# Two sums for the scatters and paired scan additions in a two-layer SSM and expert kernel

### What is the reference?

```
def step(h, inp):                      # the scan, state 16 per feature
    h = dA_t * h + dBx_t
    y_t = einsum('bdn,bn->bd', h, C_t)
...
xn = _layernorm(x)
x = x + ssm(xn) + ffn(xn)              # y + xn*D ; shared + sum over experts of mlp_e(xn) * weight
```

### What does the change do?

The scatters of even tiles add into `sum0_d[0]`, which starts with the layer's input and the shared expert, and those of odd tiles into a second array that is cleared at the start; a scatter waits for the last one into the same array. Two units (both halves of the features) are added into `y` by one transfer, and the unit results have three buffers of two units instead of four of one. A gather is begun six tiles ahead of the tick's tile instead of four. At the end both arrays are loaded, and TensorE sums the odd array and the transposed `y` in one accumulation, with products by the identity.

```diff
-    sum_d = [nc.dram_tensor(f"sum_d{l}", (T + P, D), F32).ap() for l in range(2)]
+    sum0_d = [nc.dram_tensor(f"sum0_{k}", (T + P, D), F32).ap() for k in range(2)]
+    sum1_d = nc.dram_tensor("sum1", (T + P, D), F32).ap()
...
+        for to in (sum1_d, sum0_d[1]):
+            sp.dma_start(to.rearrange("(t p) d -> p t d", p=P), yo[:, 0:1, :].to_broadcast([P, TT + 1, D])).then_inc(cleared, 16)
+        sp.dma_start(sum0_d[0][T:, :], yo[:, 0, :]).then_inc(cleared, 16)
...
-        h4 = xnT[:, :, :].rearrange("p k (b t) -> p (k b) t", t=LB)
+        h_pair = [xnT[:, k, :].rearrange("p (h t) -> p h t", t=LB) for k in range(KD)]
+        h_pair.append(areaB[:, 2 * LB:4 * LB].rearrange("p (h t) -> p h t", t=LB))
...
-                    v.wait_ge(b_full, u // 2 + 1)
-                    if u > 3:
-                        v.wait_ge(y_added[u % 4], 16 * (u // 4))
+                    v.wait_ge(b_full, pair + 1)
+                    if hf == 0 and pair > 2:
+                        v.wait_ge(y_added[(pair - 3) % 2], 16 * ((pair - 3) // 2 + 1))
...
-        def add_scan(pool, u):
-            n, hf, at = unit_views(u)
-            pool.wait_ge(hc_ready, u + 1)
-            nc.gpsimd.dma_start(y[:, hf, at], h4[:, u % 4, :], accum_op=ALU.add).then_inc(y_added[u % 4], 16)
+        def add_scan(pool, pair):
+            n, hf, at = unit_views(2 * pair)
+            pool.wait_ge(hc_ready, 2 * pair + 2)
+            if pair > 1:
+                pool.wait_ge(y_added[pair % 2], 16 * (pair // 2))
+            nc.gpsimd.dma_start(y[:, :, at], h_pair[pair % 3], accum_op=ALU.add).then_inc(y_added[pair % 2], 16)
+        def scatter_add(pool, q):
+            pool.wait_ge(s.y_ready, q + 1)
+            if q > 1:
+                pool.wait_ge(s.added[q % 2], 16 * (q // 2))
+                pool.sem_inc(s.yo_free, 1)
+            nc.gpsimd.indirect_dma_start(sum0_d[q % 2], bass.IndirectOffsetOnAxis(ap=to_i[:, q:q + 1], axis=0),
+                                         yo[:, q % 5, :], None, compute_op=ALU.add).then_inc(s.added[q % 2], 16)
...
-            for q in range(5):
+            for q in range(6):
                 gather(pool, q)
...
-            for t in range(TICKS0 + UNIT):
+            for t in range(TICKS0 + 1):
                 q, part = divmod(t, TILE)
-                if part == 0 and 5 <= q + 4 < NT0:
-                    gather(pool, q + 4)
+                if t and t % (2 * UNIT) == 0:
+                    add_scan(pool, t // (2 * UNIT) - 1)
+                if part == 0 and q + 6 < NT0:
+                    gather(pool, q + 6)
                 if part == 2 and 1 <= q <= NT0:
-                    scatter_add(pool, 0, q - 1)
-                u = t // UNIT - 1
-                if t % UNIT == 0 and u >= 0:
-                    add_scan(pool, u)
+                    scatter_add(pool, q - 1)
...
-            sp.wait_ge(s.added, 16 * NT0)
+            for k in range(2):
+                sp.wait_ge(s.added[k], 16 * (NT0 // 2))
             for b in range(NB):
                 rows = slice(4 * b, 4 * b + 4)
-                sp.dma_start(x0[:, rows, :], sum_d[0][b * L:(b + 1) * L, :].rearrange("(t p) d -> p t d", p=P)).then_inc(x_back[b], 16)
+                for to, src in zip((odd_sum, x0), sum0_d[::-1]):
+                    sp.dma_start(to[:, rows, :], src[b * L:(b + 1) * L, :].rearrange("(t p) d -> p t d", p=P)).then_inc(x_back[b], 16)
...
+                if t % 4 == 0:
+                    pe.wait_ge(x_back[t // 4], 32)
+                nc.tensor.matmul(bank[:, XB + t % 4, 0:D], ident[:, :], odd_sum[:, t, :], start=True, stop=False)
                 for hf in range(2):
-                    last = nc.tensor.transpose(bank[:, XB + t % 4, hf * P:(hf + 1) * P], y[:, hf, t * P:(t + 1) * P], ident[:, :])
+                    last = nc.tensor.matmul(bank[:, XB + t % 4, hf * P:(hf + 1) * P], y[:, hf, t * P:(t + 1) * P], ident[:, :],
+                                            start=False, stop=(hf == 1))
```

More of the change, by code:

```diff
@@ L157, in __init__ @@
             self.gathered = [sem(f"gathered{l}_{s}") for s in range(RING[l])]
-            self.combined, self.yo_free, self.added = sem(f"combined{l}"), sem(f"yo_free{l}"), sem(f"added{l}")
+            self.combined, self.yo_free = sem(f"combined{l}"), sem(f"yo_free{l}")
+            self.added = [sem(f"added{l}_{k}") for k in range(2 - l)]
             self.sum_out = sem(f"sum_out{l}")
@@ L227, in clear_sums @@
         sp.wait_ge(consts_ready, 1)
-        sp.dma_start(sum_d[1].rearrange("(t p) d -> p t d", p=P), yo[:, 0:1, :].to_broadcast([P, TT + 1, D])).then_inc(cleared, 16)
-        sp.dma_start(sum_d[0][T:, :], yo[:, 0, :]).then_inc(cleared, 16)
+        for to in (sum1_d, sum0_d[1]):
+            sp.dma_start(to.rearrange("(t p) d -> p t d", p=P), yo[:, 0:1, :].to_broadcast([P, TT + 1, D])).then_inc(cleared, 16)
+        sp.dma_start(sum0_d[0][T:, :], yo[:, 0, :]).then_inc(cleared, 16)
     def combine_store(sp, l, m):
@@ L473, in shared_vector @@
                 beside(v, c)
[L476 to L484, removed]
     LB = 2 * L
@@ L517, in _program @@
         drT = areaA[0:R0, TT * D + m0["words"]:TT * D + m0["words"] + T]
+        odd_sum = areaA[:, 0:TT * D].rearrange("p (t d) -> p t d", d=D)
         after = TT * D + m0["words"] + T
@@ L529, in _program @@
         yT_full, yT_free, x_back = sem("yT_full"), sem("yT_free"), [sem(f"x_back{b}") for b in range(NB)]
-        hc_ready, y_added = sem("hc_ready"), [sem(f"y_added{k}") for k in range(4)]
+        hc_ready, y_added = sem("hc_ready"), [sem(f"y_added{bp}") for bp in range(2)]
         def scan_rows_tensor(pe):
@@ L751, in layer0_scalar @@
             act.wait_ge(neg_a, 2)
-            act.wait_ge(cleared, 32)
+            act.wait_ge(cleared, 48)
             decay(act, 0)
@@ L795, in layer0_vector @@
                 n, hf, at = unit_views(u)
-                h = h4[:, u % 4, :]
+                pair = u // 2
+                h = h_pair[pair % 3][:, hf, :]
                 if t % UNIT == 0:
-                    v.wait_ge(b_full, u // 2 + 1)
-                    if u > 3:
-                        v.wait_ge(y_added[u % 4], 16 * (u // 4))
+                    v.wait_ge(b_full, pair + 1)
+                    if hf == 0 and pair > 2:
+                        v.wait_ge(y_added[(pair - 3) % 2], 16 * ((pair - 3) // 2 + 1))
                     nc.vector.tensor_tensor(h, dx[:, hf, at], both(BROW), ALU.mult).then_inc(bx_done, 1)
@@ L806, in layer0_vector @@
                 if t % UNIT == 2:
-                    v.wait_ge(c_full, u // 2 + 1)
+                    v.wait_ge(c_full, pair + 1)
                     v.wait_ge(da_free, u + 1)
                     nc.vector.tensor_tensor(h, h, both(CROW), ALU.mult).then_inc(hc_ready, 1)
-        def add_scan(pool, u):
-            n, hf, at = unit_views(u)
-            pool.wait_ge(hc_ready, u + 1)
-            nc.gpsimd.dma_start(y[:, hf, at], h4[:, u % 4, :], accum_op=ALU.add).then_inc(y_added[u % 4], 16)
+        def add_scan(pool, pair):
[11 more added lines that the diff above has]
+                                         yo[:, q % 5, :], None, compute_op=ALU.add).then_inc(s.added[q % 2], 16)
         def gather(pool, q):
@@ L827, in layer0_pool @@
             pool.wait_ge(s.xn_stored, 32)
-            pool.wait_ge(cleared, 32)
-            for q in range(5):
+            pool.wait_ge(cleared, 48)
+            for q in range(6):
                 gather(pool, q)
@@ L832, in layer0_pool @@
             pool.wait_ge(s.sum_out, 16)
-            for t in range(TICKS0 + UNIT):
+            for t in range(TICKS0 + 1):
                 q, part = divmod(t, TILE)
-                if part == 0 and 5 <= q + 4 < NT0:
-                    gather(pool, q + 4)
+                if t and t % (2 * UNIT) == 0:
+                    add_scan(pool, t // (2 * UNIT) - 1)
+                if part == 0 and q + 6 < NT0:
+                    gather(pool, q + 6)
                 if part == 2 and 1 <= q <= NT0:
-                    scatter_add(pool, 0, q - 1)
-                u = t // UNIT - 1
-                if t % UNIT == 0 and u >= 0:
-                    add_scan(pool, u)
+                    scatter_add(pool, q - 1)
         def sums0_store(sp):
             sp.wait_ge(s.sh_pfree, NB * 4 + 4)
-            sp.dma_start(sum_d[0][0:T, :].rearrange("(t p) d -> p t d", p=P), x0[:, :, :]).then_inc(s.sum_out, 16)
+            sp.dma_start(sum0_d[0][0:T, :].rearrange("(t p) d -> p t d", p=P), x0[:, :, :]).then_inc(s.sum_out, 16)
         def sums0_load(sp):
-            sp.wait_ge(s.added, 16 * NT0)
+            for k in range(2):
+                sp.wait_ge(s.added[k], 16 * (NT0 // 2))
             for b in range(NB):
                 rows = slice(4 * b, 4 * b + 4)
-                sp.dma_start(x0[:, rows, :], sum_d[0][b * L:(b + 1) * L, :].rearrange("(t p) d -> p t d", p=P)).then_inc(x_back[b], 16)
+                for to, src in zip((odd_sum, x0), sum0_d[::-1]):
```

(25 more changed lines are left out.)

### Where does the old version spend its time?

The page is one execution under the profiler, slowest core; times in us unless marked ns, Lnnn a source line. Parts: engine busy times, 40 slices in busy tenths (PEclk is TensorE's granted clock), DMA queues, the critical chain, the costliest instruction groups (busy, mean ns, idle before and its releaser), DMA issues.

```text
span 1447.5 us, 19594 instructions
## 1 busy us (share of the span) xinstructions
PE 1089.1 (75%) x6400; PEld 645.8 (45%) x6400; DVE 904.5 (62%) x1489; ACT 516.0 (36%) x1131; POOL 479.0 (33%) x366
## 2 busy tenths in 40 slices
PE   3551899877777677677535488799979988999796
PEld 2141555444444344444233245356645654565354
DVE  3678322388778767877762863656556656565685
ACT  2550000154444344444312011534444445344432
POOL 1000100067778777777510420122313322222000
PEclk9855999998889988988655699989989999899898
DMA  9004810056777667667674001344425433443012
GB/s 362 1 0 129 235 24 0 21 127 123 124 128 136 112 125 136 115 118 140 116 135 123 2 20 27 94 106 94 105 55 130 104 81 87 103 97 73 8 55 68
DMA packets 113199, 138.89 MB, mean 96 GB/s; under 512 B 36262, under 2 KB 99350, under 8 KB 112918
## 3 DMA queue, kind: packets, MB, share of 16 engines
q0 software_dynamic: 34976, 77.93, 29.3%
q1 hardware_dynamic: 78134, 59.82, 15.1%
HBM read 70.71 MB, written 37.23 MB: 75 GB/s over the span
## 4 chain that ended last, share of the span: by engine, by line
PE 32%; DVE 10%; DMA 8%; issue 3%; ACT 3%; SPq 1%; POOL 1%; ACTq 0%; DVEq 0%; POOLq 0%
DMA sum_d<-yo,to_i 4%; PE bank L1064 3%; PE bank L1071 3%; PE bank L1392 3%; PE bank L412 3%; PE bank L1433 3%; PE bank L1369 2%; DVE cv L1608 2%; PE bank L1382 2%; PE bank L1384 2%; PE bank L1419 2%; PE bank L421 2%; DMA crow<-cp_d 1%; PE bank L1450 1%; PE bank L1058 1%
## 5 line engine op out<-in xcount | busy, mean ns | idle before, releaser
L483 POOL DMA_INDIRECT sum_d<-yo,to_i x128 | 237.5, 1855 | 470.2 <-ACT yo L1091 377.0
L821 POOL DMA_INDIRECT xg<-xn_d,token_i x80 | 99.7, 1247 | 305.1 <-DVE to_i L361 141.3
L805 DVE TENSOR_TENSOR_SCAN xnT<-areaB,xnT 128x1024 f32<-128x1024 f32 x64 | 146.5, 2289 | 4.5
L673 PE MATMUL bank<-areaA,xgT 128*128 x320 | 133.4, 547 | 9.0 <-ACT xgT L730 5.1
L690 PE MATMUL bank<-areaA,hidT 88*128 x320 | 103.8, 453 | 28.2 <-ACT hidT L740 19.3
L1558 DVE TENSOR_TENSOR areaD<-areaD,gb 128x512 f32<-128x512 f32 x128 | 87.8, 690 | 30.4 <-ACT areaD L1519 29.9
L1519 ACT ACTIVATE areaD<-bank 128x512 f32<-128x512 f32 x128 | 76.2, 596 | 68.0 <-PE bank L1384 63.2
L665 PE MATMUL bank<-ident,xg 128*128 128x128 f32 x160 | 36.3, 312 | 72.9 <-DMA xg<-xn_d,token_i 72.9
L673 PEld LDWEIGHTS bank<-areaA,xgT 128*128 128x128 f32 x320 | 66.8, 223 | 54.0 <-issue 38.3
L690 PEld LDWEIGHTS bank<-areaA,hidT 88*128 88x128 f32 x320 | 63.0, 215 | 62.0 <-issue 55.2
L809 DVE TENSOR_TENSOR xnT<-xnT,bank 128x1024 f32<-128x1024 f32 x64 | 78.0, 1219 | 18.6 <-PE bank L643 14.6
(11 more groups left out here) (323 smaller groups left out, 2165.2 us busy)
## 6 DMA issues: line engine op xcount, KB each, us to landing
y<-xnT POOLq DMA_DIRECT2D x64, 512.0 KB, 5.3
wst<-gu_f SPq DMA_DIRECT2D x96, 176.0 KB
wst<-down_f SPq DMA_DIRECT2D x48, 176.0 KB
gu_f<-in_gu POOLq DMA_DIRECT2D x1, 5632.0 KB, 19.5
areaA<-in_gu SPq DMA_DIRECT2D x2, 2816.0 KB
down_f<-in_down POOLq DMA_DIRECT2D x1, 2816.0 KB, 24.8
areaA<-in_down SPq DMA_DIRECT2D x2, 1408.0 KB
sum_d<-yo SPq DMA_DIRECT2D x1, 2176.0 KB, 12.3
```

The source lines that it names most:

```text
L483: nc.gpsimd.indirect_dma_start(sum_d[l], bass.IndirectOffsetOnAxis(ap=to_i[:, q:q + 1], axis=0), yo[:, q % ring, :], None, compute_op=ALU. ...
L673: last = nc.tensor.matmul(bank[:, GB + q % 2, 0:2 * FI], xgT[:, q % 2, k, :], wgu0_of(e, k), start=(k == 0), stop=(k == KD - 1))
L805: nc.vector.tensor_tensor_scan(h, dA[:, u % 2, :], h, 0.0, ALU.mult, ALU.add).then_inc(da_free, 1)
L821: nc.gpsimd.indirect_dma_start(xg[:, q % 5, :], None, xn_d[0], bass.IndirectOffsetOnAxis(ap=token_i[:, q:q + 1], axis=0)).then_inc(s.gathe ...
```

### What were the times without the change?

| what | value |
|---|---|
| median of 3 runs (lowest to highest) | 1447.73 us (1430.08 to 1451.42) |
| profiled execution: its own time, span | 1449.4 us, 1447.5 us |
| mean granted clock of TensorE | 0.866 |
| first scatter of the first layer starts at | 301.3 us |
| 530 to 580 us: busy PE, DVE, ACT, POOL | 38.41, 36.81, 22.08, 36.91 us |
| 530 to 580 us: granted clock, transfer share | 0.86, 0.76 |
| idle of PE before the transposes of gathered rows | 72.9 us, ended by the gather |
| silu, one of its two operations (DVE, L773) | 328 ns |
| multiply of a unit (DVE, L801) | 1213 ns |
| issue of a gather (POOL, L821), of a scan addition (POOL, L815) | 1247 ns, 1220 ns |
| scatter, from issue to landing, median | 4.2 us |
| scan addition, from issue to landing, median | 5.3 us |

### Faster or slower?

Faster: a run takes 3.4% less time than it did.

| | before | after |
|---|---|---|
| median of 4 runs (lowest to highest), us | 1446.98 (1430.08 to 1451.42) | 1395.44 (1388.11 to 1401.69) |
| profiled execution's span, us | 1447.5 | 1386.4 |
| loop: first scan to end of the last unit's second multiply, us | 295.6 to 729.8: 434.2 | 297.0 to 667.0: 370.0 |
| way out: from there to the first operation of the next layernorm, us | 15.8 | 26.9 |
| first and last scatter start at, us | 301.3, 719.6 | 301.1, 655.0 |

The kernel became faster: the ratio is 0.966, with a 95% interval of 0.957 to 0.975, or 52 us between the medians. Up to the next layernorm the profiled execution gains 745.64 - 693.88 = 51.8 us: 64.2 in the loop, less 11.1 in the way out, less 1.4 for the later first scan.

The account below looks back on a forecast made before the run. The prediction took the serial order of the scatters to bound the first layer's joint loop. From 1448 us, 32 gained in the loop and 6 given back made 1422 us, range 1396 to 1450.

Parts of the forecast that it names:

- The likelier case: Whole kernel: a time within 2% of the kernel before, chance 0.51.
- the one with 0.44: Whole kernel: faster than before by over 2%, chance 0.44.
- What bounded the kernel: First layer's joint loop: bound by the serial order of 80 scatters, 5.3 us apart; two sums remove this limit.
- TensorE's 73 us of waiting for gathered rows: First layer's joint loop: TensorE idles 73 us before transposes of gathered rows; sooner gathers remove most of it.
- about 397 us, not 363: First scatter to last scan addition: 429 us falls to about 397, 32 gained; VectorE alone would make it 363.
- What binds next is VectorE: Joint loop after the change: VectorE's scans, multiplies and tile operations set the length, 310 + 53 = 363 us.
- What is given back: Way out: products replacing transposes cost about 4 us more, the last addition of two units 2 us more.
- mostly under the last units of VectorE: Way out: twice the rows are loaded back, mostly hidden behind VectorE's last units.
- The way to end slower: Transfers hinder one another, landing times double, loop stays 429 us: 1460 us; chance 0.05 of slower by over 2%.

Follow-up runs that it names:

- second multiply halved: The changed kernel with every unit's second multiply done on 512 of 1024 elements: 1415.07 us, ratio 0.984 to the kernel before.

### Why was the prediction right, and where it was wrong?

The forecast was 1422 us, with a range of 1396 to 1450; measured were 1395.44 us. The direction and what bound the kernel were right. The size was not: 26 us forecast, 52 measured, at the very edge of the range (0.6 us below it). The likelier case (0.51 within 2%) did not come; the one with 0.44, faster by over 2%, did.

**What bounded the kernel: right, and shown.** The forecast read the chain of waits as serial scatters: every scatter of a tile's rows waits until the last has landed, one per 5.3 us, 80 times. With that wait alone put back, and all else as changed, the kernel took 1513 us instead of 1395. That is more than the change gained, because the paired additions of 1 MB hinder serial scatters. With single additions in both kernels the wait put back costs 57 us, 1456 against 1399, and the scatters come 5.27 us apart again. With the two arrays alone, and neither paired additions nor sooner gathers, it took 1406 us. The main cause of the gain is that a scatter now waits for the one before last: the loop fell from 434.2 to 370.0 us, of which the two arrays alone give 48.5.

**TensorE's 73 us of waiting for gathered rows as a gain of the sooner gathers: wrong in its cause.** With serial scatters and sooner gathers that wait fell from 57.2 to 26.3 us in a stretch of 300 us, and the scatters stayed 5.27 us apart. With the six buffers beside them the scan's units ended 15 us sooner, but the last scatter did not, and the kernel as a whole gained nothing (1456 us against 1439, the load of the second array included). With two arrays the wait was 26.5 us when gathers kept their old lead, and gone when they were begun six tiles ahead; what that is worth by itself no run shows.

**The step that failed: the loop "about 397 us, not 363".** VectorE's own work had been added up rightly: 64 units of 4.85 us and 80 silus of 0.66 us, 363 us. Then 34 us of waiting were put on top, for GpSimd, the transfers and silus behind scans, without a row that gave them a price. From the first scatter to the last scan addition the loop took 667.3 - 301.1 = 366.2 us, 62.6 us less than the 429 of before, where 32 were forecast. In 330 to 630 us VectorE was busy 273.4 of 300 us and waited only 15.4 us for ScalarE's tanh. The waits of before (49.8 us there for the same) had come from the serial scatters in good part: with the two arrays alone they were 26.9 us, with the whole change 15.4.

**"What binds next is VectorE": only half right.** The loop ended within 4 us of VectorE's sum, but with 34 us of VectorE's work taken away it grew from 370.0 to 380.7 us. GpSimd lies at the same height: there its instructions took 252.8 of 300 us, against 234.3, because its gathers and scatters were held longer by scans that ran when they began (told below), and TensorE waited 21.9 us for gathered rows again. That this is what lengthened the loop is argued from the profile; no run relieved GpSimd alone. How the rest of the time divides between GpSimd's issues and the landing of the last but one scatter is open.

**What is given back: right in kind, too small.** 4 us for products instead of transposes and 2 for the larger last addition were forecast, 6 in all; the way out grew by 11.1 us, from 15.8 to 26.9. The forecast let the doubled load hide "mostly under the last units of VectorE". But the last scatter now lands only 5 us before VectorE ends, and the second batch's rows were back only 13 us after that end. With the load of the second array left out, the way out took 19.1 us, with the last scatter 16.1 us ahead of VectorE's end; with the arrays alone, where the last scatter started 17.9 us before VectorE's end instead of 12.0, it took 18.9 us with both loads.

**The way to end slower,** transfers that hinder one another until landing times double, did not lengthen the loop with two arrays, though the transfer share rose from 0.70 to 0.84. How long most scatters then took to land the trace does not show; the last one took 7.36 us, against a median of 4.2 before. A milder form is real: with serial scatters, paired additions of 1 MB made the kernel 57 us slower than single ones (1513 against 1456 us). A scatter with such an addition begun within 3 us of it was followed by the next after 6.68 us, any other after 5.29.

The sum as measured: 1447 - 64 (loop) + 11 (way out) + 1 = 1395 us.

### What carries over to other kernels?

When a chain of serial transfers sets a loop's pace, much of the other engines' waits in that loop can belong to it. Forecast the loop at the next engine's own work, and put waiting on top only for waits that would exist without the chain. Splitting an accumulation in two halves the chain's hold, but the second half must be brought back: see how far before the loop's end the last scatter starts, as that decides how much of the load is hidden. In this kernel a larger transfer beside a serial chain lengthened the links it overlapped; beside two chains it did not show.

### What did the runs show of the hardware?

A scan on VectorE holds up the preparation of a gather or a scatter on GpSimd that starts during it. In all runs a scatter or gather takes nearly the same time whenever it starts outside a scan, and ends nearly the same time after the scan when it starts inside one; the exceptions are seven issues in all runs that began in the first 0.04 us of a scan and were not held. For gathers of the first layer's loop, by the starts and ends in the timelines:

| kernel | started outside a scan: mean (longest), number | started inside: mean (longest), number | from the scan's end to its own, median |
|---|---|---|---|
| before | 1.01 us (1.04), 56 | 2.01 us (3.06), 19 | 0.82 us |
| after | 1.01 us (1.07), 52 | 1.42 us (2.64), 23 | 0.81 us |
| second multiply halved | 1.00 us (1.06), 45 | 2.40 us (3.05), 30 | 0.82 us |

The scatters do the same: 1.60 us outside, at most 1.65, and their end 1.4 us after the scan's when started inside (median, all runs). The scan additions do not: the 80 of all runs that started inside a scan took 1.35 us on average and at most 1.92, the 304 others 1.33, and 50 of the 80 ended before the scan did. One of the kernel after:

```profile
319.35 2.29 DVE L801 TENSOR_TENSOR_SCAN areaB<-areaB 128x1024 f32<-128x1024 f32 x1
319.95 1.34 POOL L813 DMA_DIRECT2D y<-xnT  x1
```

Gathers and scatters take their row numbers from a list on chip (`token_i`, `to_i`), a scan addition takes none; whether that is the reason is not shown. A scatter and a gather in the kernel after, on VectorE and then on GpSimd:

```profile
498.28 2.29 DVE L801 TENSOR_TENSOR_SCAN areaB<-areaB 128x1024 f32<-128x1024 f32 x1
```

```profile
499.85 2.17 POOL L821 DMA_INDIRECT sum<-yo,to_i  x1 [0.30 <-issue]
502.33 1.01 POOL L828 DMA_INDIRECT xg<-xn_d,token_i  x1 [0.31 <-ACT xgT L725]
```

The scan ends at 500.57 and the scatter at 502.02, 1.45 us later. The gather that follows runs beside a silu operation and a multiply (502.18 to 503.64) and takes its 1.01 us. These read one operand from PSUM; both inputs of the scan lie in SBUF. Of the gathers that started while a multiply ran (12 before, 17 after, 29 with the second multiply halved) none took over 1.07 us. So an issue's mean, 1.25 us for gathers on the page before, mixes two values, and the share of gathers and scatters that fall into scans depends on how the two engines' ticks happen to lie. That is how less work on VectorE went with 40 us more on GpSimd (321.8 against 282.0 us busy in the loop): the time beyond 1.01 us for a held gather and 1.60 us for a scatter adds up to 32 us in the kernel after and 72 with the second multiply halved.

The Trainium skill, page "SBUF — State Buffer", section "Who interferes with whom", says that a VectorE instruction with at most one SBUF input, outside the two-port modes, does not contend with GpSimd. The trace agrees: gathers that started outside a scan took at most 1.07 us, multiplies and silus beside them or not. The same section says of the ports that VectorE and GpSimd share that the blocked side waits for the whole instruction and does not share; the nearly constant 0.8 us from the scan's end to the gather's fits that.
